# Weight sums and thresholds in the steps, y ahead of v's taps, tiles transposed by TensorE

**Trace summary.** The page is one execution under the profiler, slowest core; times in us unless marked ns, Lnnn a source line. Parts: engine busy times, 40 slices in busy tenths (PEclk is TensorE's granted clock), DMA queues, the critical chain, the costliest instruction groups (busy, mean ns, idle before and its releaser), DMA issues.

```text
span 3314.3 us, 48564 instructions; the slowest of 8 cores (3297.4 to 3314.3 us)
## 1 busy us (share of the span) xinstructions
PE 2906.0 (88%) x17510; PEld 1710.8 (52%) x17510; DVE 2097.8 (63%) x2360; ACT 1061.9 (32%) x1589; POOL 422.9 (13%) x634
## 2 busy tenths in 40 slices
PE   1887558874679999999999899998979999999999
PEld 0333223331445766666676444444547666666765
DVE  3444327764667777777777454454477777777774
ACT  3556235540222333323232221221323333232321
POOL 2000330003200101011111210110001010111110
PEclk9999779997889999999999999999989999999999
DMA  8653795539642222222222643351332222222111
GB/s 179 161 110 91 215 262 146 161 120 266 209 159 83 77 58 77 58 71 65 71 61 55 217 129 105 95 142 49 111 102 77 58 76 60 71 63 72 55 61 39
DMA packets 218763, 359.38 MB, mean 108 GB/s; under 512 B 143840, under 2 KB 144096, under 8 KB 212064
## 3 DMA queue, kind: packets, MB, share of 16 engines
q1 hardware_dynamic: 211152, 328.49, 32.6%
q0 software_dynamic: 5792, 22.02, 4.1%
q10 hardware_dynamic: 1584, 5.77, 0.5%
HBM read 266.05 MB, written 79.69 MB: 104 GB/s over the span
## 4 chain that ended last, share of the span: by engine, by line
PE 65%; DVE 10%; ACT 8%; DMA 8%; issue 5%; POOL 2%; SPq 1%; ACTq 0%; DVEq 0%; POOLq 0%
PE psm L1389 25%; PE psm L1354 25%; PE psm L1522 4%; PE psm L1483 4%; PE mcf L1466 3%; ACT p2b L1137 3%; PE mcf L1457 2%; DVE p2b L771 2%; DMA xring<-x_in 2%; DMA rring<-x_in 2%; ACT xkv L1131 2%; DVE hmx L931 1%; DMA xTa<-xbf 1%; DVE pkv L767 1%; ACT absb L1113 1%
## 5 line engine op out<-in xcount | busy, mean ns | idle before, releaser
L1354 PE MATMUL psm<-xqT,t1b 128*128 128x256 bf16 x8192 | 904.0, 273 | 25.1 <-DMA xqT<-xbf 13.6
L1389 PE MATMUL psm<-t2b,hq 128*128 128x512 fp8e4 x4096 | 900.4, 380 | 1.5 <-DVE oring L885 1.5
L1175 ACT ACTIVATE hb<-psm,ppt,ws 128x256 f32<-128x256 f32 x1024 | 516.4, 560 | 1154.6 <-PE psm L1354 1154.4
L1354 PEld LDWEIGHTS psm<-xqT,t1b 128*128 128x128 fp8e4 x8192 | 802.7, 98 | 127.8 <-issue 26.1
L1389 PEld LDWEIGHTS psm<-t2b,hq 128*128 128x128 bf16 x4096 | 400.9, 98 | 466.7 <-issue 3.9
L931 DVE TENSOR_REDUCE hmx<-hb 128x256 f32<-128x2048 f32 (+2 forms) x160 | 465.5, 2909 | 254.0 <-ACT hb L1175 249.6
L1309 PE MATMUL psm<-xTa,winb 128*128 128x512 bf16 x1536 | 364.1, 400 | 142.3 <-ACT p2b L1137 77.4
L619 POOL TENSOR_TENSOR rring<-rring,brow 128x1024 f32<-128x1024 f32 x96 | 229.8, 2395 | 1444.3 <-DMA rring<-xc 721.3
L1309 PEld LDWEIGHTS psm<-xTa,winb 128*128 128x128 bf16 x1536 | 154.4, 102 | 351.0 <-issue 192.9
L912 DVE TENSOR_TENSOR hb<-hb,diag 128x4096 f32<-128x4096 f32 x64 | 283.0, 4422 | 3.7 <-DVE diag L906 0.5
L1322 PE MATMUL psm<-woutb,ybuf 128*128 128x512 bf16 x512 | 144.4, 447 | 132.0 <-DVE oring L858 104.3
(11 more groups left out here) (117 smaller groups left out, 2355.5 us busy)
## 6 DMA issues: line engine op xcount, KB each, us to landing
absb<-w_t SPq DMA_DIRECT2D x32, 1024.0 KB, 6.0
thr_w<-w_t SPq DMA_DIRECT2D x32, 1024.0 KB, 6.4
rring<-x_in SPq DMA_DIRECT2D x32, 512.0 KB, 7.5
xa<-oring SPq DMA_DIRECT2D x32, 512.0 KB, 6.9
xring<-xa SPq DMA_DIRECT2D x32, 512.0 KB, 3.7
rring<-xa SPq DMA_DIRECT2D x32, 512.0 KB, 4.4
xb<-oring SPq DMA_DIRECT2D x32, 512.0 KB, 3.0
xring<-xb SPq DMA_DIRECT2D x32, 512.0 KB, 3.6
```

The costliest lines, as they stand in the source:

```text
L1175: a = scalar.activation(hb[:, hc * 256:(hc + 1) * 256], bank[:, c * 256:(c + 1) * 256], AF.Gelu, bias=b1_pp[:, hc:hc + 1], scale=ws[:, 0:1])
L1354: mm = tensor.matmul(psm[:, o0:o0 + 256], t1b[:, dc * H + hc * 128:dc * H + (hc + 1) * 128], xqT[:, x0:x0 + 256], start=(dc == 0), stop=(d ...
L1389: mm = tensor.matmul(psm[:, o0 + eh * 512:o0 + (eh + 1) * 512], hq[:, (T % 4) * H + hc * 128:(T % 4) * H + (hc + 1) * 128], t2b[:, hc * D ...
```

**Timings so far.**

| | us |
|---|---|
| the profiled execution, its own time | 3315.89 |
| its span (slowest core) | 3314.3 |
| all executions, lowest and median of 2 | 3313.32, 3507.99 |
| steps of sequence 0: first matmul, last | 51.5, some 343 |
| output projections of sequence 0 end, steps of sequence 1 begin | some 474 to 482 |
| output projections of sequence 1 | 728.6 to 861 |
| first matmul of the feed-forward, after a wait for the last projection | 869.7 |
| TensorE, waits before 1100 us: out projections for VectorE's add (L858) | 104.3 in 23 waits |
| the same: steps for ScalarE's products (L1137) | 77.4 in 29 waits |
| the same: steps for the transposed tiles (DMA xTa<-xbf) | 55.0 in 2 waits |
| ScalarE, 60 to 700 us: products (L1135) for VectorE's gating (L792) | 160.2 in 24 waits |

**Reference program.**

```python
# x: (16, 2048, 1024)
z = layernorm(x) @ W_in + b_in                    # 3 x 1024 columns
q, k, v = split(causal_conv3(z) + short_b)        # depthwise, 3 taps
y = q * (causal_conv4(k * v) + inner_b)           # depthwise, 4 taps
x = x + y @ W_out + b_out
# feed-forward: w = mean(|W|); Wq = clip(round(W / w), -1, 1) * w; x by rows to 8 bits
h = gelu(quant(layernorm(x)) @ Wq1.T)
x = x + quant(h) @ Wq2.T
# then attention over the 2048 rows of a sequence, and the feed-forward once more
...
```

**Patch.** Three things are changed. The parts of W1 and W2 are summed two to a step in the first eight steps and one to a step in the next sixteen, through two buffers (absb now lies at 0, over thr_w); the threshold parts run one to a step from step 10 on, so that 22 are done at the end of the steps. VectorE's gating of y, and TensorE's inner convolution ahead of it, stand before v's part of a step, and each of k and v has its own tap operations. The 32 tiles of the first sublayer are transposed by TensorE into PSUM and copied to xTa by VectorE (0 to 15) or ScalarE (16 to 31). Some loads move: W_v's copy to bf16 goes from block 3 (step 6) to the feed-forward's third group, W_out's load from block 1 to block 4, and W_q's and W_k's from the start of the second projections to their tile 8.

The diff, cut to its core:

```diff
...
-    absb = at(8 * K, "absb", [128, 2048], F32)
+    absb = at(0, "absb", [128, 2 * 2048], F32)
...
-            if n:
-                sync.wait_ge(s_abs, n)
-            sync.dma_start(out=absb[:], in_=w_part(n)).then_inc(s_abl, 16)
+            buf = abl(n)[0]
+            if n >= 2:
+                sync.wait_ge(s_abs, n - 1 if n < 16 else n)
+            sync.dma_start(out=absb[:, buf * 2048:(buf + 1) * 2048], in_=w_part(n)).then_inc(s_abl[buf], 16)
 
         def attn_a(s):
             if s == 0:
                 for t, d in ((ppt, pp), (identb, ident_b), (identf, ident_f), (maskb, causal)):
                     sync.dma_start(out=t[:], in_=d).then_inc(s_const, 16)
-                for X in range(16):
-                    transpose_x(X)
-                    if 8 <= X < 13:
-                        load_x(X + 3)
+                for X in range(11, 16):
+                    load_x(X)
+                load_abs(0)
+                load_abs(1)
                 load_res(0)
                 load_res(1)
                 for X in range(16, 19):
                     load_x(X)
-                for n in range(17):
+                for n in range(2, 17):
                     load_abs(n)
                 thr_load(0)
+                load_abs(17)
+                load_abs(18)
+                for n in range(10, 16):
+                    load_abs(9 + n)
+                    thr_store(n - 10)
             else:
-                for n in range(16):
-                    if n % 2 == 0 and n < 14:
-                        load_abs(25 + n // 2)
-                    thr_store(n)
+                for n in range(16, 32):
+                    if n < 23:
+                        load_abs(9 + n)
+                    thr_store(n - 10)
                 sync.wait_ge(s_amm, 96)
-                for n in range(4):
-                    sync.wait_ge(s_ths[0], 32 * (n + 1))
-                    sync.wait_ge(s_ths[1], 32 * (n + 1))
-                    load_t1(0, n)
             for i in range(NT):
-                if s == 0:
-                    transpose_x(16 + i)
                 store(16 * s + i)
-                if s == 0 and i % 2:
-                    load_abs(17 + i // 2)
                 if s == 0 and i < 13:
                     load_x(16 + i + 3)
                 if s == 0 and i == 13:
                     load_x(32)
                     load_x(33)
-                if s == 1 and 3 <= i < 10:
-                    thr_store(13 + i)
+                if s == 1 and i in (0, 2, 4, 6):
+                    n = i // 2
+                    sync.wait_ge(s_ths[0], 32 * (n + 1))
+                    sync.wait_ge(s_ths[1], 32 * (n + 1))
+                    load_t1(0, n)
...
-                if w == 1:
+                if w == 4:
                     gpsimd.dma_start(out=brow[:], in_=b_out.partition_broadcast(128)).then_inc(s_brow, 16)
                     gpsimd.dma_start(out=woutb[:].rearrange("p (c d) -> p c d", c=DC),
                                      in_=wout.rearrange("(c p) d -> p c d", p=128)).then_inc(s_wo, 16)
-                if w == 3:
-                    gpsimd.dma_start(out=wv_s, in_=wv_t).then_inc(s_wvs, 16)
             if s == 0:
                 gpsimd.wait_ge(s_brow, 16)
                 ln(16)
                 ln(17)
-            else:
-                gpsimd.wait_ge(s_y, 64)
-                for p, wt in ((0, wqb), (1, wkb)):
-                    gpsimd.dma_start(out=wt[:].rearrange("p (c d) -> p c d", c=DC),
-                                     in_=wqk[p * D:(p + 1) * D, :].rearrange("(c p) d -> p c d", p=128),
-                                     ).then_inc(s_wqk, 16)
             for i in range(NT):
                 add_bias(16 * s + i)
                 if s == 0 and i + 2 < NT:
                     ln(16 + i + 2)
                 if s == 1 and i in (4, 5):
                     ln(32 + i - 4)
+                if s == 1 and i == 8:
+                    gpsimd.wait_ge(s_y, 64)
+                    for p, wt in ((0, wqb), (1, wkb)):
+                        gpsimd.dma_start(out=wt[:].rearrange("p (c d) -> p c d", c=DC),
+                                         in_=wqk[p * D:(p + 1) * D, :].rearrange("(c p) d -> p c d", p=128),
+                                         ).then_inc(s_wqk, 16)
...
+                if f == 0 and k == 2:
+                    gpsimd.dma_start(out=wv_s, in_=wv_t).then_inc(s_wvs, 16)
...
-        def taps_q(n):
-
-            h = n % 2
-            p2 = p2b[:, h * 1024:(h + 1) * 1024]
-            vector.wait_ge(s_pr, 3 * n + 1)
-            own(vector.tensor_tensor(p2, p2, p1b[:, h * 1024:(h + 1) * 1024], OP.add))
-            fence()
-            own(vector.tensor_tensor(p2, p2, p0b[:, h * 1024:(h + 1) * 1024], OP.add))
-
-        def taps_kv(n):
+        def t_evict(X):
+            vector.wait_ge(s_tx, X + 1)
+            vector.tensor_copy(xTa[:].rearrange("p (c n) -> p c n", c=DC)[:, :, X * 128:(X + 1) * 128],
+                               mb(("T", X)).rearrange("p (c n) -> p c n", c=DC)).then_inc(s_te, 1)
+
+        def taps(n, st):
 
             j, h = n % 16 // 2, n % 2
-            p2 = p2b[:].rearrange("p (s x) -> p s x", s=3)[:, 1:3, h * 1024:(h + 1) * 1024]
-            for k in (1, 0):
+            p2 = p2b[:, st * S + h * 1024:st * S + (h + 1) * 1024]
+            vector.wait_ge(s_pr, 3 * n + st + 1)
+            t1, t0 = p1b[:, h * 1024:(h + 1) * 1024], p0b[:, h * 1024:(h + 1) * 1024]
+            if st:
+                t1, t0 = pkv[:, 0:1024], pkv[:, 1024:2048]
                 fence()
-                for st in (1, 2):
-                    if k == 1:
-                        vector.wait_ge(s_pr, 3 * n + st + 1)
+                for k, out in ((1, t1), (0, t0)):
                     c = st * 8 + j
                     x0 = (st - 1) * XP + 2 + k + h * 1024
-                    ins = vector.tensor_scalar(pkv[:, (st - 1) * 1024:st * 1024], xkv[:, x0:x0 + 1024],
-                                               sw_pp[:, 3 * c + k:3 * c + k + 1], None, OP.mult)
+                    own(vector.tensor_scalar(out, xkv[:, x0:x0 + 1024], sw_pp[:, 3 * c + k:3 * c + k + 1], None, OP.mult))
+                fence()
+            own(vector.tensor_tensor(p2, p2, t1, OP.add))
+            fence()
+            ins = vector.tensor_tensor(p2, p2, t0, OP.add)
+            if st:
+                ins.then_inc(s_u, 1)
+                vector.wait_ge(s_u, 2 * n + st)
+            else:
                 own(ins)
-                fence()
-                ins = vector.tensor_tensor(p2, p2, pkv[:].rearrange("p (s x) -> p s x", s=2), OP.add)
-                if k:
-                    own(ins)
-                else:
-                    ins.then_inc(s_u, 1)
-            vector.wait_ge(s_u, n + 1)
+
+        def mul_kv(n):
+            j, h = n % 16 // 2, n % 2
...
-        for X in range(4, 16):
-            stats(X)
+        for X in range(16):
+            if X + 4 < 16:
+                stats(X + 4)
+            t_evict(X)
         for m in range(32):
             ins = vector.tensor_scalar(dw[:, m * 128:(m + 1) * 128], identb[:], iw_pp[:, m:m + 1], None, OP.mult)
         ins.then_inc(s_dw, 1)
         for s in range(NSEQ):
             for n in range(16 * s, 16 * s + 16):
-                taps_q(n)
-                taps_kv(n)
+                taps(n, 0)
+                if n in (8, 24):
+                    asum_of(s)
+                taps(n, 1)
+                if n in (9, 25):
+                    scale_of(s)
                 if n % 16:
                     gate_y(n - 1)
-                if s:
-                    thr(n - 16)
+                taps(n, 2)
+                mul_kv(n)
+                if n >= 10:
+                    thr(n - 10)
             if s == 0:
                 stats(16)
                 stats(17)
             gate_y(16 * s + 15)
-            asum_of(s)
...
-                if i == 2:
-                    scale_of(s)
                 if s == 1 and i in (4, 5):
                     stats(32 + i - 4)
                 if s == 1 and i in (8, 11):
                     quant_x(32 + (i == 11))
-                if s == 1 and 3 <= i < 10:
-                    thr(13 + i)
...
-                if X >= 2:
+                if X >= 64:
                     scalar.wait_ge(s_dt[dt_of(X - 2)[0]], dt_of(X - 2)[1])
+                elif X >= 2:
+                    scalar.wait_ge(s_tx, X - 1)
                 if X >= 66:
                     scalar.wait_ge(s_cd, X - 65)
             scalar.activation(out, x_at(X), AF.Identity, bias=nm[:, c:c + 1],
                               scale=rstd[:, c:c + 1]).then_inc(s_xn, 1)
 
+        def t_evict(X):
+            scalar.wait_ge(s_tx, X + 1)
+            if X == 16:
+                scalar.wait_ge(s_amm, 48)
+            lo = X % NT * 128
+            scalar.copy(xTa[:].rearrange("p (c n) -> p c n", c=DC)[:, :, lo:lo + 128],
+                        mb(("T", X)).rearrange("p (c n) -> p c n", c=DC)).then_inc(s_te, 1)
+
         def abs_sum(n):
```

(103 more changed lines are left out.)

**Predicted.** It took a ScalarE-VectorE loop to bound the steps and full DMA engines the output projections: 50 + 38 + 40 + 40 + 30 - 10 = 188 us off 3316, or 3128 us; predicted 3130 us, range 3080 to 3195.

**Outcome.** Change in run time: -4.0%.

The changed kernel is faster: ratio 0.9604 to the kernel before, 95% interval 0.9589 to 0.9619. Its lowest time is 3180.86 us against 3312.27 us; the profiled execution took 3181.68 us, with a span of 3180.1 us. Executions in which the cores of one die ran at a lower granted clock are left out of this comparison; over all of them the median is 3354.83 us for the changed kernel and 3314.59 us for the kernel before.

What follows compares the result with a forecast made beforehand.

Steps and rivals of the forecast that it cites:

- A loop between ScalarE and VectorE sets the pace, and opens: First sublayer's steps: products wait for the gating two steps earlier, behind v's taps; gating y first leaves 12.8 to 13 us.
- The loop's sum of 16.0 us: First sublayer's steps: seven products and one weight sum, some 10.4 us, then about 5.6 us of v's taps, k times v, gating.
- 50 us in the first sequence's steps: First sequence, 16 steps of the first sublayer: 12.8 to 13 us a step, down from 16.0 us, saves 50 us.
- 38 us in the second sequence's steps: Second sequence, 16 steps of the first sublayer: 12.8 to 13 us a step, down from 15.4 us, saves 38 us.
- 30 us at the head: Kernel's start: TensorE's transposes no longer queue behind x loads, so step 1 starts some 30 us earlier.
- 6.2 us a tile for 8.7, 40 us, in the output projections of sequence 0: First output projections, DMA engines full at about 250 GB/s: eight weight parts and the DMA transposes leave, saving 40 us.
- 40 us in the projections of sequence 1: Second output projections: seven threshold parts leave and q's and k's weights start later, saving 40 us.
- 10 us return in the feed-forward: Feed-forward's first group: one more threshold part and weights that may land late cost 10 us.

**Why the forecast was right in direction and too large in size.**

The main cause of the gain is the pace of the steps. With the gating of y ahead of v's part and separate tap operations for k and v put alone into the kernel before, the kernel took 0.9768 of its time, 77 us of the 131 us. The two belong together in this number: with only the order put back in the changed kernel, it lost 22 us (0.9604 to 0.9670), and the separate taps were not tested alone. ScalarE's products had waited 160 us for the gating; that loop took 16.0 us a step with a weight sum, and 14.1 us without one, where TensorE has 12.1 us of matmuls.

The other parts, by the difference of the ratios: the moved sums, thresholds and loads together 45 us (0.9768 to 0.9631, all tiles by DMA in both), the transposes on TensorE some 9 us (0.9631 to 0.9604, intervals that overlap slightly), at the head, where the trace shows 16 us. The 45 us were not taken apart by a run; in the traces of the two kernels the output projections fell from 134.9 to 110.0 us in sequence 0 and from 146.9 to 114.9 us in sequence 1; they had carried 8 weight parts and 7 threshold parts. Part of the gain was paid for elsewhere: first to last gating rose from 196.4 to 200.2 us in sequence 0 and from 187.1 to 200.0 us in sequence 1, and all behind the first feed-forward matmul from 2444.2 to 2457.4 us.

Point by point:

- "A loop between ScalarE and VectorE sets the pace, and opens": right. The forecast was 12.8 to 13 us a step; most steps took 12.1 us (TensorE's own load) in sequence 0 and 12.6 us (VectorE's with a threshold part) in sequence 1. The loop's sum of 16.0 us, 10.4 us of ScalarE and 5.6 us of VectorE, agreed by luck: the trace has 9.5 us, as ScalarE's products start only 1.0 to 1.1 us apart, and 6.4 us. The reason was incomplete too: with only the order undone a step took 14.4 us, not 16. The separate taps had shortened the tail behind v's product from 6.4 to 4.8 us.
- "50 us in the first sequence's steps": it was 40 us, or 37 us from the first gating to the last. The pace was better than forecast, but a step 9 of 19.4 us and one of 17.8 us were not in the sum. TensorE waited there for the scale of W1, made on VectorE behind k's taps; with the scale made one part of the step earlier, the interval was 13.5 us. The second falls on a 13.3 us load of a threshold part, beside DMA engines that are full from 200 to 220 us; its cause was not tested.
- "38 us in the second sequence's steps": 34.8 us between the first matmuls of two stages, but near only by where the stage is cut. From the first gating to the last it was 19.8 us, a miss of 18 us: the mean interval fell from 15.1 to 13.7 us and not from 15.4 to 12.9. With gating order and separate taps alone it was 32.8 us. In the changed kernel intervals of 20.0 us (TensorE waits 7.2 us there for the scale of W2; with the scale earlier it was 17.3 us) and 17.0 us (a tap add of 5.08 us beside two of GpSimd's bias adds, shown in the last section) were not in the sum.
- "30 us at the head", for the start of step 1: that start came 13.4 us earlier, 67.4 us instead of 80.8. The first gating came 27.6 us earlier, and only this number is near the forecast, by luck. With DMA transposes in the changed kernel it came at 100.2 us instead of 84.1 us, so 16 us are the transposes. With the order and the separate taps alone in the kernel before it came at 108.5 us instead of 111.7, 3 us; the other 8 us came with the moved work.
- "6.2 us a tile for 8.7, 40 us, in the output projections of sequence 0": this is the step whose mechanism failed. The stage lost 6.6 us between first matmuls, a miss of 33 us, but part of that is the cut: I had counted 8.7 us a tile to 482 us, where steps of sequence 1 had been running since 473.7 us. From the last gating of sequence 0 to the first of sequence 1 the slowest core took 25.3 us less and the median core 34.5 us less. The step took the DMA engines' fullness for the bound. Their share fell from 0.87 to 0.68 over the stage, yet two tiles took 15.4 us, 7.7 us each, and not 6.2 (18.8 us before). The pace is the loop add, load of x, statistics, GpSimd's constants, bias add, add. On the slowest core its load got 2 us shorter (9.3 to 9.8 us before, 7.2 to 7.5 us after), and the transposed tiles added nothing. On the six cores with loads of 5.5 to 5.9 us the load is mostly off the chain, and what is left, the same work through GpSimd, took 7.1 to 7.3 us a tile. With GpSimd's constants put behind the next bias add and no transfer changed, two tiles took 11.7 us instead of 15.4 and the kernel 25 us less.
- "40 us in the projections of sequence 1": 27.9 us. The loads of residuals there take 5 to 16 us beside W1's ternary parts and W_q's and W_k's weights, at a DMA share of 1.06 from 700 to 720 us. This term was mis-sized; no run tested why.
- "10 us return in the feed-forward": all behind its first matmul took 2.7 us more. Over the kernels run here this stretch took 2444 to 2457 us, so a term of a few microseconds there can't be told from the rest.

Over all stages the terms missed by 54 us in the two traces (188 forecast, 134.2 found). The time of 3181 us lies in the range, with the projections' pace taken from a bound that was not there and the second sequence's steps forecast better than they ran.

**What to carry to other kernels.**

Where no engine is full, write out the loop from one instruction to its next instance, across the engines, and put on it only what stands ahead of the next link; work of the same engine that stands behind the link (the second weight sum) is free. Full DMA engines in a window don't show that they are the bound: ask whether a load is issued only when something else is done, and take the load's latency from the rows, on every core: here it was 5.7 us on six cores and 7.4 us on two of one execution, and 10 us of the stage hung on it. Cut a stage at the same event of the loop in both kernels; a first matmul can run long before its stage gets going. Look at in-order engines for a short operation that must wait for a load and stands ahead of one that needn't.

**What the runs showed of the hardware.**

One tap add of VectorE on 128x1024 bf16, 0.69 us in all its neighbours, took 5.08 us while GpSimd ran two bias adds on 128x1024 f32, which had started just before. The timeline of the changed kernel (start us, length us, engine, line):

```profile
559.10 0.69 DVE L785 TENSOR_TENSOR p2b<-p2b,pkv 128x1024 bf16<-128x1024 bf16 x1
...
559.76 4.66 POOL L635 TENSOR_TENSOR rring<-rring,brow 128x1024 f32<-128x1024 f32 x2
...
559.89 5.08 DVE L787 TENSOR_TENSOR p2b<-p2b,pkv 128x1024 bf16<-128x1024 bf16 x1
```

It ended 0.6 us after GpSimd's second add, about as if it had run behind both. It cost the step: it makes the interval of 17.0 us between two gatings (548.29 to 565.28), where most take 12.6 us. The same was seen with the scale of the weights made earlier (5.06 us); with the gating put back behind v's part a tap multiply of 0.49 us took 5.12 us, and in the kernel before a threshold operation of 2.35 us took 4.24 us beside a bias add of 3.18 us. The Trainium skill says in "GPSIMD Engine Reference", section "Key points", that GpSimd shares its SBUF interfaces with VectorE, with contention for VectorE instructions with two SBUF inputs or in a 2-port mode. The trace agrees for the tap add, which has two SBUF inputs; the tap multiply has one tensor input, and whether it ran in such a mode the trace doesn't show.

TensorE's granted clock was 1.00 (2.4 GHz) in the windows of sequence 0's steps where it ran 19.9 of 20 us (100 to 160 us), and 0.83 on average in the projections of sequence 0, where it waited in every tile. Two transposing copies of equal size differ by engine: from PSUM to xTa, 128x1024 bf16, VectorE took 0.67 us and ScalarE 0.99 us in the changed kernel.
